# Two layers of cross-attention and mixture-of-experts feed-forward: second pair of query-weight buffers, projection spread over four quarters, reciprocal sums through DRAM, packed router weights

**Trace summary.** One profiled execution on the slowest core, in us unless ns is written; L12 is line 12 of the kernel. 1 busy time (PEld: TensorE's weight loads), 2 busy tenths in 40 slices (PEclk: granted clock), 3 DMA queues, 4 the chain that ended last, 5 costly groups with the idle time before them and its releaser, 6 DMA issues.

```text
span 3726.7 us, 43325 instructions
## 1 busy us (share of the span) xinstructions
PE 3549.8 (95%) x16896; PEld 2808.0 (75%) x16896; DVE 1948.2 (52%) x2520; ACT 1762.9 (47%) x2471; POOL 1178.8 (32%) x591
## 2 busy tenths in 40 slices
PE   8999999999999999999899999999999999999998
PEld 7666678788788788787776666787887887887876
DVE  5776322455555555555557663224555555555555
ACT  3678622454354454454236785224544544543542
POOL 5678843111111111111356887431021021021112
PEclk9999999999999999999999999999999999999999
DMA  5111334202102102100251113342020021021002
GB/s 179 40 44 28 103 115 141 80 23 68 35 23 66 38 20 66 39 18 29 81 176 39 41 30 105 113 139 79 23 73 30 23 69 33 23 68 34 18 31 72
DMA packets 185883, 229.02 MB, mean 61 GB/s; under 512 B 19600, under 2 KB 128144, under 8 KB 185680
## 3 DMA queue, kind: packets, MB, share of 16 engines
q1 hardware_dynamic: 185680, 226.26, 19.3%
HBM read 180.59 MB, written 32.77 MB: 57 GB/s over the span
## 4 chain that ended last, share of the span: by engine, by line
PE 84%; issue 5%; DVE 4%; ACT 4%; POOL 2%; DMA 1%; SPq 0%; ACTq 0%; DVEq 0%
PE ps L693 21%; PE ps L695 20%; PE ps L694 20%; PE ps L835 8%; PE ps L782 3%; PE ps L874 3%; PE ps L853 3%; PE ps L871 2%; PE ps L872 2%; ACT e L1266 1%; POOL pl L1344 1%; PE ps L759 1%; ACT ph L1105 1%; DVE half L1556 1%; POOL gl L1344 1%
## 5 line engine op out<-in xcount | busy, mean ns | idle before, releaser
L1105 ACT ACTIVATE ph<-ps 128x512 fp32r<-128x512 f32 x768 | 459.2, 599 | 812.1 <-PE ps L835 812.0
L1481 DVE TENSOR_TENSOR pl<-ps,ph 128x512 fp32r<-128x512 f32 x768 | 523.4, 685 | 397.2 <-ACT ph L1105 388.7
L1344 POOL TENSOR_TENSOR qwl<-qraw,qwh 128x1024 fp32r<-128x1024 f32 x64 | 152.4, 2381 | 1648.4 <-ACT qwh L1105 1648.4
L1344 POOL TENSOR_TENSOR gl<-graw,gh 128x1024 fp32r<-128x1024 f32 (+1 forms) x204 | 419.9, 2060 | 761.0 <-ACT gh L1105 760.7
L1696 DVE TENSOR_REDUCE nmax<-ps 128x1 f32<-128x1536 f32 x256 | 449.9, 1757 | 390.8 <-PE ps L695 390.8
L1105 ACT ACTIVATE gh<-graw 128x1024 fp32r<-128x1024 f32 (+1 forms) x204 | 188.4, 923 | 677.1 <-PE ps L695 655.1
L1344 POOL TENSOR_TENSOR pl<-e,ph 128x1024 fp32r<-128x1024 f32 x192 | 454.3, 2382 | 90.0 <-ACT ph L1181 90.0
L835 PE MATMUL ps<-ident,e 128*128 128x128 f32 x3072 | 461.7, 274 | 2.0 <-ACT e L1266 2.0
L835 PEld LDWEIGHTS ps<-ident,e 128*128 128x128 f32 x3072 | 385.9, 142 | 101.8 <-issue 4.7
L1266 ACT ACTIVATE e<-ps,nmax 128x1536 f32<-128x1536 f32 x256 | 394.7, 1542 | 142.9 <-DVE nmax L1696 142.9
L1556 DVE TENSOR_REDUCE half<-ps 128x1 f32<-128x512 f32 x512 | 347.3, 690 | 165.3 <-PE ps L782 162.6
(11 more groups left out here) (182 smaller groups left out, 6472.9 us busy)
## 6 DMA issues: line engine op xcount, KB each, us to landing
graw<-in_wo_dram SPq DMA_DIRECT2D x80, 512.0 KB, 3.4
qraw<-in_wq_dram SPq DMA_DIRECT2D x64, 512.0 KB, 4.1
craw<-in_ctxT_dram SPq DMA_DIRECT2D x32, 512.0 KB, 3.4
graw<-in_w_kv_dram SPq DMA_DIRECT2D x48, 256.0 KB, 2.8
graw<-in_wq_dram SPq DMA_DIRECT2D x16, 512.0 KB, 4.7
qp<-qh SPq DMA_DIRECT2D x128, 64.0 KB, 2.0
graw<-in_wbase_dram SPq DMA_DIRECT2D x16, 512.0 KB, 3.4
graw<-in_w_kv_dram SPq DMA_DIRECT2D x16, 512.0 KB, 4.1
```

Of the source, the lines that this page charges most:

```text
L1105: return sc.activation(o, i, ACT.Copy, scale=scale)
L1344: return po.tensor_tensor(o, i, h.bitcast(F32), ALU.subtract)
L1481: return v.tensor_tensor(o, i, h.bitcast(F32), ALU.subtract)
```

**Timings so far.**

| | before |
|---|---|
| median of 3 runs | 3733.68 us (3733.52 to 3738.86) |
| profiled execution, its own time | 3728.48 us |
| span of the profile | 3726.7 us |
| TensorE matmul busy | 3549.8 us, 95% |
| VectorE busy | 1948.2 us, 52% |
| ScalarE busy | 1762.9 us, 47% |
| GpSimd busy | 1178.8 us, 32% |
| mean granted TensorE clock | 0.988 |

**Task.**

```python
x = x + L0_xattn(_layernorm(x), ctx, ...)   # 32 heads of 32, 8 key/value heads
x = x + L0_ffn(_layernorm(x), ...)          # dense + 8 experts of rank 16, top 2, router: logits = x @ W_router.T
x = x + L1_xattn(_layernorm(x), ctx, ...)
x = x + L1_ffn(_layernorm(x), ...)          # 64 experts of rank 8, top 16, router: (x @ Wq_w.T) @ keys.T

def L1_xattn(latents, context, Wq, Wk, Wv, Wo):   # 32 heads of 128, 4 key/value heads
    hidden = concatenate([context, latents], axis=1)          # 1024 + 512 rows
    q = latents @ Wq;  k = hidden @ Wk;  v = hidden @ Wv
    scores = einsum('bqhgd,bkhd->bhgqk', q, k) / sqrt(128)
    attn = softmax(scores, axis=-1)
    return einsum('bhgqk,bkhd->bqhgd', attn, v) @ Wo
```

**Change tried.** Four things are changed. (1) The query weights have a second pair of split buffers (`qwh2`, `qwl2`), used in turn, so the split of a head's weights no longer waits for the projection of the head before; splits, loads and the steps of the projection are put elsewhere, two steps in each quarter. (2) The reciprocals no longer pass through TensorE: they are stored to DRAM and loaded back, broadcast to all partitions, and the scaling reads them with a stride of four. (3) At the start of a group the fourth tile's scores come ahead of the projection's second half, and the second head's first scores wait for one exponential fewer. (4) The high and low parts of the router weights stand side by side in one stationary tile of 48 columns, which makes two matmuls of three; the two parts of the logits are added afterwards, or by the keys being held twice.

```diff
+        inv1s = nc.dram_tensor("inv1s", [B * H1, T], F32).ap()
-        wrh = sb("wrh", [P, DC, P], F32R)
-        wrl = sb("wrl", [P, DC, P], F32R)
-        keys_sb = sb("keys_sb", [RD1, E1], F32)
+        wrp = [sb(f"wrp{i}", [P, DC, RM], F32R) for i in range(2)]
+        keys_sb = sb("keys_sb", [RM, E1], F32)
+            qwh2 = sb("qwh2", [P, DC, P], F32R, part)
+            qwl2 = sb("qwl2", [P, DC, P], F32R, part)
+        qws = ((qwh, qwl), (qwh2, qwl2))
...
 # SyncE
-            sp.dma_start(keys_sb[:, :], keysT).then_inc(const_dma, 16)
+            wait(dve_c, 4)
+            for row in (0, RL):
+                sp.dma_start(keys_sb[row:row + RD1, :], keysT).then_inc(const_dma, 16)
...
+                def store_inv1(u, j):
+                    wait(rinv_done, u + 1)
+                    sp.dma_start(inv1s[ds(u, 1), :].rearrange("a (p t) -> p (a t)", p=P), rinv[:, j % 2, :]).then_inc(inv1_stored, 16)
+                def load_inv1(u):
+                    wait(act_done, u + 1)
+                    wait(inv1_stored, u * 16 + 16)
+                    sp.dma_start(rb1[:, :], inv1s[ds(u, 1), :].to_broadcast([P, T])).then_inc(rb1_landed, 16)
                 for h in range(KV1):
                     load_wo1(h, 0)
                     load_wo1(h, 1)
-                    for j in range(2 if h == 0 else 3, R1 + 3):
-                        load_head(h, j)
-                    if h + 1 < KV1:
-                        wait(s_ready, tile1(b, h + 1, 0, 0))
-                        load_k1(h + 1, 0, S)
-                        load_k1(h + 1, S, S1)
+                    if h == 0:
+                        load_head(h, 2)
+                    for j in range(R1):
+                        load_head(h, j + 3)
+                        store_inv1(unit1(b, h, j), j)
+                        load_inv1(unit1(b, h, j))
+                        if j == R1 - 2 and h + 1 < KV1:
+                            wait(s_ready, tile1(b, h + 1, 0, 0))
+                            load_k1(h + 1, 0, S)
+                            load_k1(h + 1, S, S1)
...
 # TensorE
-                        if h > 0 or j >= 3:
-                            pe.wait_ge(rb_done, unit1(b, h, j) - 1)
+                    wh, wl = qws[j % 2]
                     for c in cs:
-                        mm = mm3(ps[:, q_bank(j), :], qwh[:, c, :], qwl[:, c, :], xh[:, c, :], xl[:, c, :], c == 0, c == DC - 1)
+                        mm = mm3(ps[:, q_bank(j), :], wh[:, c, :], wl[:, c, :], xh[:, c, :], xl[:, c, :], c == 0, c == DC - 1)
...
-                        mm = mm3(ps[:, ROUTER, :], wrh[:, c, :], wrl[:, c, :], xh[:, c, :], xl[:, c, :], c == 0, c == DC - 1)
+                        w = wrp[p // 2][:, c, :]
+                        pe.matmul(ps[0:RM, ROUTER, :], w, xh[:, c, :], start=c == 0, stop=False)
+                        mm = pe.matmul(ps[0:RM, ROUTER, :], w, xl[:, c, :], start=False, stop=c == DC - 1)
...
-                        pe.wait_ge(e_done, a + (2 if j > 0 else 1))
+                        pe.wait_ge(e_done, a + (1 if j == 0 or (j, t) == (1, 0) else 2))
...
                     if h == 0:
                         emptied1(TB1[0])
                         q_project(h, 0, list(range(DC)))
-                        scores1(0, 0)
                         emptied1(QB)
                         q_project(h, 1, [0, 1])
+                        scores1(0, 0)
                         scores1(0, 1)
...
                         q_project(h, 2, [0, 1, 2, 3])
                         scores1(0, 2)
+                        scores1(0, 3)
                         q_project(h, 2, [4, 5, 6, 7])
-                        scores1(0, 3)
-                    q_steps = [{3: [0, 1], 4: [2], 5: [3], 6: [4, 5], 7: [6], 8: [7]}, {c: [c - 1] for c in range(1, DC + 1)}]
+                    q_first = {1: [0], 2: [1], 4: [2, 3], 5: [4], 7: [5, 6], 8: [7]}
+                    q_rest = {1: [2], 2: [3], 4: [4], 5: [5], 7: [6], 8: [7]}
+                    q_next = {10: [0], 11: [1]}
...
-                                if c in q_steps[j > 0] and projects(h, j):
-                                    q_project(h, j + 2, q_steps[j > 0][c])
+                                if projects(h, j):
+                                    steps = q_first if j == 0 else q_rest
+                                    if c in steps:
+                                        q_project(h, j + 2, steps[c])
+                                if c in q_next and j < R1 - 1 and projects(h, j + 1):
+                                    q_project(h, j + 3, q_next[c])
...
-                            if t == 3:
-                                if h * R1 + j + 2 < H1:
-                                    pe.wait_ge(qt_lo, head1(b, h, j) + 4)
-                                else:
-                                    pe.wait_ge(rb_done, unit1(b, h, j) + 1)
-                                broadcast_rinv(QB, lambda i: rinv[:, j % 2, i, 0:1].to_broadcast([P, P]), rinv_done, unit1(b, h, j) + 1, unit1(b, h, j))
...
 # ScalarE
                     sc.wait_ge(q_landed, u * 16 + 16)
-                    sc.wait_ge(qt_done, u + 1)
-                    hi(qwh[:, :, :], qraw[:, :, :]).then_inc(q_hi, 1)
+                    if u > 1:
+                        sc.wait_ge(qt_done, u)
+                    hi(qws[u % 2][0][:, :, :], qraw[:, :, :]).then_inc(q_hi, 1)
...
-                                if t == 3 and i == 0 and h * R1 + j + 3 < H1:
+                                if t == 0 and i == 0 and h * R1 + j + 3 < H1:
                                     q_split(head1(b, h, j + 3))
...
-                            if t == TT - 1:
-                                copy_rb(unit1(b, h, j), rb1[:, :], QB)
...
 # VectorE
-                    v.wait_ge(rb_done, u + 2)
-                    v.tensor_tensor(o, ps[:, PVB, :], rb, ALU.mult).then_inc(act_done, 1)
+                    v.wait_ge(rb1_landed, u * 16 + 16)
+                    v.tensor_tensor(o.rearrange("p (t n) -> p t n", t=TT), ps[:, PVB, :].rearrange("p (t n) -> p t n", t=TT),
+                                    rb.rearrange("p (n t) -> p t n", t=TT), ALU.mult).then_inc(act_done, 1)
```

More of the change, by code:

```diff
@@ L27 @@
 RD1 = 16
-RC0 = 32
+RL, RM = 32, 48
 N1 = E1 * RK1
@@ L84 @@
 NI0 = 2 * GT + 1
-NDV = 34
+NDV = 35
 def block_program(nc, x_in, ctxT, w_kv0, w_kv1, wq0, wo0, lnw, wbase, bbase, a0, b0, wr0,
@@ L132, in block_program @@
         rs = sb("rs", [P, 2, TT, R0], F32)
-        rinv = sb("rinv", [P, 2, TT, R0], F32)
+        rinv = sb("rinv", [P, 2, TT], F32)
         pv = sb("pv", [P, TT, 14], F32)
@@ L185, in block_program @@
             gwide0 = sb("gwide0", [P, TT, P], F32, part)
-            logT = sb("logT", [P, T], F32, part)
+            logT = sb("logT", [RM, T], F32, part)
         with ExitStack() as part:
@@ L192, in block_program @@
             m16 = sb("m16", [P, TT, 16], F32, part)
-            q16T = sb("q16T", [RD1, T], F32, part)
+            q16T = sb("q16T", [RM, T], F32, part)
             gwide1 = sb("gwide1", [P, TT, N1], F32, part)
@@ L267, in block_program @@
         rinv_done = sem("rinv_done")
-        rb_ready = sem("rb_ready")
-        rb_done = sem("rb_done")
+        inv1_stored = sem("inv1_stored")
+        rb1_landed = sem("rb1_landed")
         t_ready = sem("t_ready")
@@ L627, in _ @@
                 load_g(G_KV1 + 3, rows(w_kv1, 3))
+                load_q(head1(b, 0, 1), wq1_tile(1))
                 wait_stores(ST_V1, ST_KV1)
@@ L633, in _ @@
                     load_g(G_KV1 + c, rows(w_kv1, c))
-                load_q(head1(b, 0, 1), wq1_tile(1))
                 for i in range(1, 8):
@@ L836, in transpose_p @@
                     tr.then_inc(t_ready, 1)
[L838 to L843, removed]
                 def scores0(g, j, u):
@@ L939, in _ @@
                         for t in range(TT):
-                            tr = pe.transpose(ps[:, ROUTED, t * P:(t + 1) * P], logT[:, t * P:(t + 1) * P], ident[:, :])
+                            tr = pe.transpose(ps[:, ROUTED, t * P:t * P + RM], logT[:, t * P:(t + 1) * P], ident[0:RM, 0:RM])
                         tr.then_inc(ff_pe, 1)
@@ L1107, in _ @@
             sc.sem_inc(e_done, 2)
-            sc.sem_inc(rb_done, 1)
             sc.sem_inc(exp0_done, GT + 2)
[L1110 to L1113, removed]
+            sc.wait_ge(const_dma, 16 * 5)
+            sc.wait_ge(dve_c, 4)
+            hi(wrp[0][:, :, 0:E0], wr0_raw[:, :, :]).then_inc(const_hi, 1)
+            hi(wrp[1][:, :, 0:RD1], wr1_raw[:, :, :]).then_inc(const_hi, 1)
             for b in range(B):
@@ L1197, in p_split @@
                     hi(o[:, slot, :], ps[:, bank, :]).then_inc(p_hi, 1)
[L1199 to L1203, removed]
                 for g in range(KV0):
@@ L1254, in _ @@
                 xt_split(2)
+                q_split(head1(b, 0, 0))
                 for c in range(2, DC):
                     g_split(G_KV1 + c)
-                q_split(head1(b, 0, 0))
+                q_split(head1(b, 0, 1))
                 for k in range(8):
```

(32 more changed lines are left out.)

**Predicted.** The prediction took TensorE, busy 95% of the span, to bound both passes. Its terms, 45 + 28 + 9 + 7 + 3 - 7 = 85 us less, gave 3649 us, range 3625 to 3685.

**After the run.** New time over old: 0.982, so faster.

The changed kernel takes 3668.83 us (median of 4 runs, 3663.37 to 3672.26) against 3736.27 us for the kernel before beside it: a ratio of 0.982, 95% interval 0.9808 to 0.9832, 67.4 us less. The time lies in the range that was given. The forecast was 3649 us, 20 us less; of the gain of 85 us that it rests on, 17.6 us did not come.

The account below looks back on a forecast made before the run.

Parts of the forecast that it names:

- TensorE bounds the time, so removed matmuls and removed waits count: Both passes: TensorE is busy 95% of the span, so only its removed matmuls or removed waits count.
- The last quarter of a head: Head's end: broadcast leaves, two projection steps cover the wait for the exponential; 0.7 us x 64 heads, 45 us.
- The start of a group: Before the second head's first scores: the 3.51 us wait for the fourth tile's exponential goes; eight groups, 28 us.
- that the first group of a pass would gain like the others: Group starts: all eight groups, first ones included, were counted at 3.5 us each, 28 us.
- the harm of the earlier splits: First quarter of a head, where ScalarE now splits query weights: some 5 us of short waits given back.
- strongest way to the other side: Single queue: reciprocals' store and load delay query weights, 2.5 us x 64 heads, 160 us, about 3809 us; slower 0.04.
- The output projection's weights: Output projection: waits for the weights' low half, 14.0 us in 8, shrink as GpSimd's query split moves earlier; 9 us.
- Routers: Routers: one matmul of three falls away in 8 chunks, 2 routers, 2 passes; 32 x 0.23 = 7 us.
- The small terms: Early first projections hide some 3 us of first-query evacuation; some 2 us given back at the start, loads behind VectorE's memsets.
- The reciprocals' trip through DRAM stays hidden: Within a head: the trip has about 20 us against landings of 2 to 4 us each, so should stay hidden.

**Why the prediction came out as it did, and where it missed.**

The measured outcome, 3668.83 against 3736.27 us, has two main causes, and a loss that took a part of them back. TensorE loses no time any more at the end of a head, and no longer waits 3.51 us at the start of a group of heads. With the projection's steps put back into three quarters of a head, the changed kernel took 3704.24 us (35.4 us lost); with the old order at the start of a group it took 3703.21 us (34.4 us lost); with both it took 3740.97 us, about the time before the change. The new order at the start alone, put into the kernel before, gained 41.7 us. The second pair of query-weight buffers, the reciprocals through DRAM and the packed router weights make no gain in sum without these two; the buffers and the free PSUM bank are what lets the projection go on into the fourth quarter, which is read from the code and was not run by itself.

Between the two traces lie 63.0 us. From the third head's first scores to a group's last scores 6.1 us went in six groups and 5.3 us in the last group of each pass, 47.5 us together. From a group's first scores to the second head's second block of scores 27.5 us went in the six later groups, and 12.7 us were added in the two first groups. The remaining stretches nearly cancel.

**TensorE bounds the time, so removed matmuls and removed waits count.** That was the prediction's premise. It held for waits at the starts of groups, and only partly for matmuls and for the other waits. A matmul saved just ahead of a wait is mostly given back: with the four broadcast transposes gone but the steps not spread, a middle head still took 28.1 us against 28.37 before.

**The last quarter of a head.** The prediction took 0.7 us off each of 64 heads, 45 us, provided that the freed time did not turn into a wait for the exponential, and named the six matmuls moved there as the cover. This condition was the point. A middle head went from 28.37 to 27.45 us, and the 47.5 us counted above are close to the 45.

**The start of a group.** The prediction took the wait of 3.5 us out of eight groups, 28 us. The mechanism held in the six later groups, where the size was too small: their starts fell from between 24.39 and 25.62 us to 20.19 us, 4.2 to 5.4 us each, because the wait that went had a cost behind it. In the kernel before, after 3.51 us of idle TensorE, a granted clock of 0.81 and then 0.63 stood in the next six microseconds; after the change it is 1.00 all through. The level in these stretches is the lower one, 1.2 GHz: in the changed kernel with the old order at the start, a window with 0.50 granted has its matmuls 0.43 us apart and not 0.23. The Trainium skill, "TensorE: Matmul & The Clock Gate", section "What's actually happening", says that the array runs at 1.2 GHz when it has been idle and at 2.4 GHz when busy; this trace agrees. By that rule the removed wait is worth more than its own length, which is what the runs show.

**The step that failed: that the first group of a pass would gain like the others.** The prediction counted all eight groups and put the harm of the earlier splits at 5 us of short waits. The later groups gained 11.1, 11.2 and 7.2 us in the first pass and 11.1, 10.9 and 10.0 in the second, but the first groups -0.1 and 1.6. There the split of the third head's query weights was moved ahead of the first exponential in ScalarE's order, while their load kept its place behind the last key and value stores and the value loads in the single queue. ScalarE sat idle 12.30 us for the landing and TensorE 8.33 us for ScalarE, and at a granted clock of 0.50 in the three microseconds behind that. With that one load issued earlier and nothing else changed, the kernel took 3645.43 us, 23 us less, and the first groups 237.01 and 238.22 us instead of 247.85 and 247.26. This is the size of the whole miss: 3645 against the 3649 that was forecast. The prediction's strongest way to the other side was query weights that land late; it held the reciprocals' store and load to be the reason, at each of 64 heads. They did land late at two heads, but for their own place in the queue, ahead of any reciprocal.

**The output projection's weights.** The prediction took 9 us from TensorE's waits for their low half. The waits fell as it said, from 14.0 to 3.3 us, but the time did not come: in the six groups concerned 10.5 us of them went, and 11.0 us of waits for VectorE's low part of the exponentials stand in the same stretch instead, where there were none. GpSimd now makes the low half of the weights before the last values of the group are through. VectorE's split of the attention's output (`al<-act,ah`) falls beside it, takes up to 2.91 us where it took 0.69 us, and holds up the low part of the exponentials behind it in VectorE's order. From the first query projection of a pass to the end of its last output projection there were 26 such long splits in a pass before and 32 after: two more in each of three groups. That the overlap is the cause follows from these rows (none of VectorE's splits there took over 0.71 us with GpSimd idle, in either kernel); no run moved GpSimd's work alone. From the last scores to the output projection all eight groups together gained 3.6 us, with the transposes that left.

**Routers.** The prediction took 7 us for 32 matmuls; about 5 us came: the stage with the first router fell from 11.74 to 10.87 us in the first pass and by 0.90 us in the second, and the stretch from the last norm's transposes to the last projection, with the second router in it, by 1.4 and 1.7 us. The two matmuls of a chunk now start every 0.60 us, as VectorE delivers a low half (eight in 4.87 us), so not each of the 32 saved matmuls counts.

**The small terms.** The prediction took 3 us from the evacuation of the first queries; those waits (3.0 us before) no longer appear. It gave back 2 us at the start of the kernel; 0.75 us were lost there by the first transposes (59.10 and 59.85 us).

**The reciprocals' trip through DRAM stays hidden.** This held: the first one's load was issued at 708.00 us and used at 737.1 us, with a landing of 4.1 us in the median, and TensorE's waits for the scaling that uses them are 2.2 us in all (0.8 before).

**Not foreseen: stages that the change does not touch take longer.** The products with the base weights and with the layer-1 values take 1.0 us more each, in each pass, some 4 us in all, because smaller tiles for the router weights and the reciprocals move the tiles behind them to other addresses. With 1120 unused bytes per partition laid in, so that the tiles stood where they had been less a multiple of 4096 bytes, both stages returned to their old times (43.96 against 43.95 us, and 50.94 against 50.93).

So the total came near for reasons that partly offset each other: the starts of the later groups and the middle heads gave more than was counted, the output projection and the addresses less, and the first groups took 23 us back.

**What to carry to other kernels.**

Where an engine that bounds the time still waits in one stretch of a regular loop, look for work in the neighbouring stretches that can be moved in: taking work out of that stretch mostly lengthens the wait (here 0.26 us a head were left of the 0.92 that both together gave). When an instruction is moved forward in an engine's order, follow its operands back through the queue that loads them, at the first round of the loop too, where nothing has run ahead yet. Price a wait of some microseconds on TensorE with the clock of the stretch behind it. And when a wait is gone from a trace, look whether the stretch around it is shorter: another wait may stand in its place.

**What the runs showed of the hardware that was not expected.**

A VectorE operation with both operands in SBUF was held up by GpSimd's work beside it, and one with an operand in PSUM was not. In the kernel after, in layer 1's attention and output projections, all 64 splits `al<-act,ah` that overlapped a GpSimd operation took more than 0.70 us, up to 2.91, and all 130 splits `pl<-ps,ph` that overlapped one took 0.70 us or less.

The distance between matmuls of one shape, at a granted clock of 1.00, depended on where the tiles lie in the partition: 0.2342 us against 0.2290 us in the product with the layer-1 values, moved back by unused bytes alone.

A VectorE multiplication of the same size took longer with its second operand read at a distance of four floats. The rows of the tile it writes (duration in ns: least, median, most) are, before and after:

```profile
L1609 DVE TENSOR_TENSOR act<-ps,rb x64: 677/681/693, 725.6 to 3606.1; 128x512 f32<-128x512 f32 x64
```

```profile
L1617 DVE TENSOR_TENSOR act<-ps,rb x64: 1051/1092/1097, 737.1 to 3544.6; 128x512 f32<-128x512 f32 x64
```

That is 1.09 against 0.68 us in the median. The Trainium skill, "SBUF — State Buffer", section "Door 1: The DMA port swizzle (why `[64,N]` ≈ `[32,N]`)", says that SBUF is read in lines of 16 bytes and that an access which goes to a new line pays for it; here each element lies 16 bytes from the last, and the rows agree in direction. That the pattern also has one dimension more was not separated from it. VectorE was 54% busy, and what these 64 x 0.41 = 26 us cost the whole was not measured.
